# X blocks issued by ScalarE, projection weights a head ahead in three parts, shared DRAM rows, twelve closing row tiles

## The diff under test

Four things are changed.

1. ScalarE issues the X blocks, at the start of the unit behind the one in which the slot's last block was used up; SyncE issues transposes alone.
2. The weights of head h + 2 are loaded during head h, in three parts at units 4, 12 and 20, into the slot that the projection of head h left. Before, those of head h + 1 came whole at unit 1 of head h.
3. `OTK` and `XB` are no DRAM tensors of their own any more: they are the first 24 of the 31 blocks of `XS`, and only the last 7 blocks are filled with zeros. Rows of `XS` that no token is written to then hold old values; what comes of them is never gathered.
4. The closing stage has 12 slots for its row tiles, where it had 8. The 40 shared gate and up groups that are left for this stage are spread over the 28 first tiles (one or two each), where they stood two to a tile in the first 20.

```diff
-fFF = [(30080 + 2048 * i) // 2 for i in range(8)]
+fFF = [(30080 + 2048 * i) // 2 for i in range(10)] + [(58752 + 2048 * i) // 2 for i in range(2)]
...
+    E["OTK"] = E["XS"][0:2 * T, :].rearrange("(t r) o -> t (r o)", r=2)
+    E["XB"] = E["XS"][2 * T:3 * T, :].rearrange("(p r) o -> p (r o)", r=2)
...
+def scalar_x(e, c, s, b):
+    ab, af = views(c)
+    if b >= 2:
+        e.wait_ge(s["pj_mm"], 6 * (b - 1))
+    e.dma_start(out=ab(bX[b % 2], 2048), in_=c.E["XB"][128 * (b % 16):128 * (b % 16) + 128, :]
+                ).then_inc(s["ld_xa%d" % (b % 2)], 16)
...
 def scalar_attn(e, c, s):
...
     for u in range(NU + 5):
+        while u < NU and b < 16 * (H - 1) and block_unit(b - 2) < u:
+            e.wait_ge(s["s_mm"], 8 * u + 1)
+            scalar_x(e, c, s, b)
+            b += 1
...
 def sync_attn(e, c, s):
...
-        while b < 16 * (H - 1) and block_unit(b - 2) < u:
-            sync_x(e, c, s, b)
-            b += 1
         e.wait_ge(s["comb"], u + 1)
...
-    if u % 8 == 4 and u // 8 < NB:
-        b = u // 8
+    if u % 32 == 30 and u // 32 < NB - 3 * T // BS:
+        b = 3 * T // BS + u // 32
...
-        if qt == 1 and 1 <= h < H - 1:
-            e.wait_ge(s["pj_mm"], 96 * h)
-            e.dma_start(out=ab(bW[(h + 1) % 2], 6144), in_=E["WH"][128 * (h + 1):128 * (h + 2), :]
-                        ).then_inc(s["ld_w%d" % ((h + 1) % 2)], 16)
+        if qt in (4, 12, 20) and h < H - 2:
+            i = qt // 8
+            if h >= 1:
+                e.wait_ge(s["pj_mm"], 96 * h)
+            e.dma_start(out=ab(bW[h % 2] + 2048 * i, 2048), in_=E["WH"][128 * (h + 2):128 * (h + 3), 2048 * i:2048 * i + 2048]
+                        ).then_inc(s["ld_w%d" % (h % 2)], 16)
...
+def final_groups(t):
+    return range(min(40, (10 * t + 6) // 7), min(40, (10 * t + 16) // 7))
...
-    for k in range(8):
-        for i in range(4):
-            tensor_down_shared(e, c, s, k, i)
-            if k < 5:
-                tensor_gu(e, c, s, 34 + k, 2 * i)
-                tensor_gu(e, c, s, 34 + k, 2 * i + 1)
+    for t in range(NT):
+        tensor_down_shared(e, c, s, t // 4, t % 4)
+        for g in final_groups(t):
+            tensor_gu(e, c, s, 34 + g // 8, g % 8)
...
 def gpsimd_final_load(e, c, s, t):
     ab, af = views(c)
-    if t >= 8:
-        e.wait_ge(s["out%d" % (t % 8)], 16 * (t // 8))
...
+    if t >= 12:
+        e.wait_ge(s["out%d" % (t % 12)], 16 * (t // 12))
```

More of the change, by code:

```diff
@@ L109 @@
     "s_ev", "ld_f0", "ld_f1", "ld_f2", "ld_f3", "ld_f4", "ld_f5", "ld_f6", "ld_f7",
+    "ld_f8", "ld_f9", "ld_f10", "ld_f11",
     "ld_ya0", "ld_ya1", "ld_ya2", "ld_ya3", "ld_yb0", "ld_yb1", "ld_yb2", "ld_yb3",
     "y1_add", "y2_add", "f_st", "f_ag", "f_var", "f_ln", "f_rstd", "f_norm",
-    "out0", "out1", "out2", "out3", "out4", "out5", "out6", "out7",
+    "out0", "out1", "out2", "out3", "out4", "out5", "out6", "out7", "out8", "out9", "out10", "out11",
 )
@@ L132, in build_program @@
     E["Y"] = dt("Y", [T, D], F32, kind="ExternalOutput").ap()
-    for n, s, d in (("XB", [16 * 128, 2048], BF16), ("OTK", [T, 2048], BF16), ("X1F", [T, D], F32), ("X1B", [T, D], BF16),
+    for n, s, d in (("X1F", [T, D], F32), ("X1B", [T, D], BF16),
                     ("WG", [NE * 128, 4096], BF16), ("WU", [NE * 128, 4096], BF16), ("WD", [NE * 128, 4096], BF16),
@@ L386, in tensor_attn @@
                     if g == 0:
-                        e.wait_ge(s["ld_w%d" % ((h + 1) % 2)], 16 * ((h + 1) // 2 + 1))
+                        e.wait_ge(s["ld_w%d" % ((h + 1) % 2)], 16 + 48 * ((h + 1) // 2))
                     if g % 6 == 0:
@@ L392, in tensor_attn @@
                     proj_group(e, c, c.PJ[G % 2], bW[(h + 1) % 2], bX[b % 2], g % 6).then_inc(s["pj_mm"], 1)
+def scalar_x(e, c, s, b):
[4 more added lines that the diff above has]
+                ).then_inc(s["ld_xa%d" % (b % 2)], 16)
 def scalar_attn(e, c, s):
     ab, af = views(c)
+    e.wait_ge(s["xb_out"], 16 * 8)
+    scalar_x(e, c, s, 0)
+    scalar_x(e, c, s, 1)
+    b = 2
     for u in range(NU + 5):
+        while u < NU and b < 16 * (H - 1) and block_unit(b - 2) < u:
+            e.wait_ge(s["s_mm"], 8 * u + 1)
+            scalar_x(e, c, s, b)
+            b += 1
         for i in range(8):
@@ L492, in vector_attn @@
                                        ).then_inc(s["otm"], 1)
[L495 to L500, removed]
 def sync_attn(e, c, s):
@@ L505, in sync_attn @@
     e.wait_ge(s["xb_out"], 16 * 8)
-    sync_x(e, c, s, 0)
-    sync_x(e, c, s, 1)
-    b = 2
     for u in range(NU):
-        while b < 16 * (H - 1) and block_unit(b - 2) < u:
-            sync_x(e, c, s, b)
-            b += 1
         e.wait_ge(s["comb"], u + 1)
@@ L854, in scalar_ffn @@
     for k in range(8):
-        if k < 5:
-            for f in range(8):
-                scalar_silu(e, c, s, gu_n(34 + k, f))
+        for t in range(4 * k, 4 * k + 4):
+            for g in final_groups(t):
+                scalar_silu(e, c, s, gu_n(34 + g // 8, g % 8))
         e.wait_ge(s["f_var"], 4 * k + 4)
@@ L1010, in vector_final_norm @@
     k = t // 4
-    f = fFF[t % 8]
+    f = fFF[t % 12]
     if t % 4 == 0:
@@ L1019, in vector_final @@
     ab, af = views(c)
-    f, st, d = fFF[t % 8], fS2[t % 8], 124 + t
-    e.wait_ge(s["ld_f%d" % (t % 8)], 16 * (t // 8 + 1))
+    f, st, d = fFF[t % 12], fS2[t % 8], 124 + t
+    e.wait_ge(s["ld_f%d" % (t % 12)], 16 * (t // 12 + 1))
     e.wait_ge(s["down_mm"], d + 1)
@@ L1065, in vector_ffn @@
             vector_hmul(e, c, s, 3 + b, f)
[L1066 to L1071, removed]
+    for t in range(NT):
+        vector_final(e, c, s, t)
+        for g in final_groups(t):
+            vector_hmul(e, c, s, 34 + g // 8, g % 8)
     for t in range(28, 32):
@@ L1102, in gpsimd_final_load @@
     ab, af = views(c)
-    if t >= 8:
-        e.wait_ge(s["out%d" % (t % 8)], 16 * (t // 8))
-    e.dma_start(out=af(fFF[t % 8], 1024), in_=c.E["X1F"][128 * t:128 * t + 128, :]).then_inc(s["ld_f%d" % (t % 8)], 16)
+    if t >= 12:
+        e.wait_ge(s["out%d" % (t % 12)], 16 * (t // 12))
+    e.dma_start(out=af(fFF[t % 12], 1024), in_=c.E["X1F"][128 * t:128 * t + 128, :]).then_inc(s["ld_f%d" % (t % 12)], 16)
 def gpsimd_ffn(e, c, s):
@@ L1113, in gpsimd_ffn @@
     e.wait_ge(s["wcast"], 16 * 48)
-    e.wait_ge(s["xs_zero"], 16 * NB)
+    e.wait_ge(s["xs_zero"], 16 * (NB - 3 * T // BS))
     gpsimd_weights(e, c, s, 0)
@@ L1128, in gpsimd_ffn @@
     e.wait_ge(s["down_mm"], 4 * (NB - 2))
-    for t in range(6):
+    for t in range(4):
         gpsimd_final_load(e, c, s, t)
@@ L1134, in gpsimd_ffn @@
         gpsimd_gather(e, c, s, t)
+    gpsimd_final_load(e, c, s, 4)
+    gpsimd_final_load(e, c, s, 5)
     gpsimd_final_load(e, c, s, 6)
@@ L1153, in sync_out @@
     e.wait_ge(s["f_norm"], t + 1)
-    e.dma_start(out=c.E["Y"][128 * t:128 * t + 128, :], in_=af(fFF[t % 8], 1024)).then_inc(s["out%d" % (t % 8)], 16)
+    e.dma_start(out=c.E["Y"][128 * t:128 * t + 128, :], in_=af(fFF[t % 12], 1024)).then_inc(s["out%d" % (t % 12)], 16)
 def sync_ffn(e, c, s):
@@ L1159, in sync_ffn @@
     e.wait_ge(s["disp"], 16 * 64)
-    for q in range(3, 38):
+    for q in range(3, 37):
         sync_xt(e, c, s, q)
-    for t in range(3):
+    sync_out(e, c, s, 0)
+    sync_xt(e, c, s, 37)
+    for t in range(1, 7):
         sync_out(e, c, s, t)
     sync_xt(e, c, s, 38)
-    for t in range(3, NT):
+    for t in range(7, NT):
         sync_out(e, c, s, t)
-    for i in range(8):
-        e.wait_ge(s["out%d" % i], 16 * 4)
+    for i in range(12):
+        e.wait_ge(s["out%d" % i], 16 * len(range(i, NT, 12)))
 def swz(m):
```

## The program it belongs to

```python
# per core: X [4096, 1024]; 8 heads, each with two 128-wide query/key branches and a 256-wide value
Q1, K1, Q2, K2, V = projections of X by Wq, Wk, Wv, head by head
attn = softmax(Q1 @ K1.T * s) - lam * softmax(Q2 @ K2.T * s)
O = rms_norm(attn @ V) * rms_scale * (1 - LAMBDA_INIT)
x = layernorm(X + concat_heads(O) @ Wo.T)
top2 = top_k(softmax(x @ router_w), 2)                    # 16 experts
shared = silu(x @ sgw) * (x @ suw) @ sdw                  # width 1024
routed = sum over top2 of p_e * (silu(x @ g_e) * (x @ u_e) @ d_e)   # width 512
Y = layernorm(x + routed + shared)
```

## Baseline

| what | value |
|---|---|
| time, median of 3 runs | 4704.72 us (4676.14 to 4958.68) |
| the profiled execution's own time | 4722.28 us |
| its span, slowest core | 4720.7 us (cores: 4562.1 to 4720.7) |
| busy TensorE, ScalarE, VectorE, GpSimd | 3937.0, 2483.6, 2125.4, 361.5 us |
| granted TensorE clock, mean of the slowest core | 0.919 |
| exponentials of ScalarE, L411 | 2,048 of 1,023 ns, each with an accumulator read of 203 ns |
| X blocks, 512 KB, issue to landing, median | 4.4 us (112 of them) |
| weight loads of a head, issue to landing, median | 14.0 us (8 of them) |
| zero fills of `XS`, issue to landing, median | 7.7 us (31 of them) |
| busy TensorE in 1200 to 1650 us, in 300 to 750 us | 410.32 us, 368.93 us of 450 |
| granted clock in the same two stretches | 0.97, 0.88 |
| busy TensorE, VectorE in 4400 to 4720 us | 192.26 us, 168.95 us of 320 |

### Profiler output for the unedited kernel

One profiled execution on the slowest core, in us unless ns is written; L12 is line 12 of the kernel. 1 busy time (PEld: TensorE's weight loads), 2 busy tenths in 40 slices (PEclk: granted clock), 3 DMA queues, 4 the chain that ended last, 5 costly groups with the idle time before them and its releaser, 6 DMA issues.

```text
span 4720.7 us, 71262 instructions; the slowest of 8 cores (4562.1 to 4720.7 us)
## 1 busy us (share of the span) xinstructions
PE 3937.0 (83%) x24231; PEld 2357.3 (50%) x24231; DVE 2125.4 (45%) x4039; ACT 2483.6 (53%) x4712; POOL 361.5 (8%) x456
## 2 busy tenths in 40 slices
PE   7889589879899998978949887976783999999873
PEld 6556356556666665656626653442331444444331
DVE  1555355555555655555535554642340111113555
ACT  2767467767777776766737777941110232332110
POOL 0000000000000000000000000000005111111111
PEclk9999788989999999989979998998896999999986
DMA  8777976877788886796897778989966799885433
GB/s 180 139 150 149 118 135 141 154 143 144 147 169 158 160 167 141 156 143 140 171 88 153 146 145 160 175 140 165 206 160 233 193 253 258 252 250 172 129 114 136
DMA packets 1398147, 770.86 MB, mean 163 GB/s; under 512 B 1316498, under 2 KB 1316660, under 8 KB 1382324
## 3 DMA queue, kind: packets, MB, share of 16 engines
q1 hardware_dynamic: 1335828, 437.40, 51.9%
q0 software_dynamic: 45600, 296.39, 25.1%
q10 hardware_dynamic: 16368, 32.51, 2.2%
HBM read 403.47 MB, written 196.08 MB: 127 GB/s over the span
## 4 chain that ended last, share of the span: by engine, by line
PE 48%; DMA 17%; SPq 11%; DVE 9%; ACT 5%; another core or an unknown queue 5%; issue 4%; POOL 0%; DVEq 0%; ACTq 0%; POOLq 0%
PE PS L370 11%; PE PS L379 10%; PE PS L252 8%; DMA AB<-XB 7%; SPq L516 7%; DMA AB<-AB 5%; PE PS L740 5%; PE PS L729 5%; ACT AB L411 5%; PE PS L763 5%; SPq L689 3%; PE PS L255 3%; DVE AB L440 3%; DMA AB<-YS,AB 2%
## 5 line engine op out<-in xcount | busy, mean ns | idle before, releaser
L411 ACT ACTIVATE AB<-PS 128x1024 bf16<-128x1024 f32 x2048 | 2072.9, 1023 | 844.2 <-PE PS L370 614.2
L379 PE MATMUL PS<-AB 128*128 128x256 bf16 x8192 | 1266.7, 279 | 209.3 <-DMA AB<-AB 206.6
L370 PE MATMUL PS<-AB 128*128 128x512 bf16 x4096 | 1261.1, 390 | 37.4 <-ACT AB L411 18.1
L379 PEld LDWEIGHTS PS<-AB 128*128 128x128 bf16 x8192 | 816.9, 100 | 781.7 <-issue 290.8
L252 PE MATMUL PS<-AB 128*128 128x256 bf16 x4096 | 558.5, 284 | 197.6 <-DMA AB<-XB 196.9
L464 DVE CAST AB<-PS 128x256 bf16<-128x256 f32 x672 | 283.3, 422 | 811.8 <-PE PS L252 660.8
L440 DVE TENSOR_TENSOR AB<-AB 128x4096 bf16<-128x4096 bf16 x256 | 584.4, 2283 | 5.9 <-DVE AB L434 0.5
L252 PEld LDWEIGHTS PS<-AB 128*128 128x128 bf16 x4096 | 412.2, 102 | 271.9 <-issue 211.2
L370 PEld LDWEIGHTS PS<-AB 128*128 128x128 bf16 x4096 | 367.5, 100 | 240.2 <-issue 196.3
L822 ACT ACTIVATE AB<-PS 128x512 bf16<-128x512 f32 x188 | 112.2, 597 | 644.8 <-PE PS L729 433.2
L881 DVE TENSOR_TENSOR AB<-AB,PS 128x512 bf16<-128x512 bf16 x188 | 127.4, 687 | 695.3 <-PE PS L740 589.6
(11 more groups left out here) (128 smaller groups left out, 1871.4 us busy)
## 6 DMA issues: line engine op xcount, KB each, us to landing
AB<-XB SPq DMA_DIRECT2D x112, 512.0 KB, 4.4
YS<-AB ACTq DMA_DIRECT2D x31, 1024.0 KB, 12.4
WG<-gw POOLq DMA_DIRECT2D x16, 1024.0 KB, 9.6
OTK<-AB POOLq DMA_DIRECT2D x64, 256.0 KB, 3.6
WU<-uw POOLq DMA_DIRECT2D x16, 1024.0 KB, 9.4
WD<-dw POOLq DMA_DIRECT2D x16, 1024.0 KB, 9.8
AB<-XN POOLq DMA_DIRECT2D x32, 512.0 KB, 11.0
X1F<-AB SPq DMA_DIRECT2D x32, 512.0 KB, 5.7
```

The costliest lines, as they stand in the source:

```text
L370: mm = e.matmul(c.SP[br][:, 512 * b:512 * b + 512], ab(bQ[h % 2] + 4096 * br + 128 * qt, 128), ab(bK[h % 2] + 4096 * br + k0 + 512 * b, 51 ...
L379: mm = e.matmul(c.OV[v % 2], ab(bPT[v % 3] + 128 * kt, 128), ab(bV[(v // 32) % 2] + 256 * kt, 256), start=(kt == 0), stop=(kt == 31))
L411: e.activation(ab(dst + 1024 * j, 1024), c.SP[br], AF.Exp, scale=SCALE, accum_out=af(fD[u % 2] + 4 * br + j, 1)).then_inc(s["exps"], 1)
```

## Forecast, written ahead of the run

The prediction took TensorE as attention's busiest engine, idle mostly for DMA, with ScalarE's 2,511 us limiting further shrinking, and TensorE and VectorE alternating as the closing stage's limit. 4,705 - 170 - 140 - 95 = 4,300 us, range 4,190 to 4,420.

## On the chip

Change in run time: -9.2%.

The changed kernel is faster: 0.9076 of the time before, 95% interval 0.8956 to 0.9197. Its runs took 4,241.48 and 4,279.91 us, those of the kernel before 4,676.14, 4,701.85 and 4,704.72 us.

The account below looks back on a forecast made before the run.

Parts of the forecast that it names:

- X blocks wait about 5 us behind a transpose's issue, 170 of 197 us go: In attention: X blocks wait behind a transpose SyncE is issuing; with ScalarE issuing them, 170 of TensorE's 197 us wait go.
- 140 of the 207 us of waits for transposes go with the weight load: In attention: long transpose waits come at each head's weight load; three parts and fewer zero fills take 140 of 207 us.
- Nothing counted for the clock: In attention: shorter waits should lift the granted clock, but ScalarE's 2,511 of roughly 3,010 us leave little room; nothing more counted.
- Closing stage 95 us: In the closing stage: twelve slots take the store VectorE's gathers wait behind (151.7 us) off the path; 95 us gained.
- The strongest way to a slower kernel, 5 us of ScalarE for each X block: In attention: 112 X issues each hold ScalarE about 5 us, 560 us more, some 4,860 us in all; chance of slower 0.02.
- The sum, 405 us and 4,300 us: Whole kernel: gains of 170, 140 and 95 us, together 405, taken from 4,705 us, give 4,300 us.

## Afterwards

### Why the prediction came out right, and where it was off

The main cause of the gain of 9.2% is that X blocks no longer wait in SyncE's in-order queue behind transposes. With ScalarE issuing them and nothing else changed, attention shortened by 176 us (median of eight cores, 2,957 to 2,781), and TensorE's wait for X blocks went from 189 us to none. The closing stage is next with 119 us by itself, the weights a head ahead in three parts give 100 us by themselves, and the shared rows with fewer zero fills 55 us, of which some 20 may be chance. The three parts in attention add up to 331 us where the whole change gave 319.

- *X blocks wait about 5 us behind a transpose's issue, 170 of 197 us go.* Right in kind, and all 197 us went. But the issue was less than half of the delay. In the median an X block went out 11.7 us behind the start of its unit: for 6.2 us the transpose ahead of it in SyncE's queue had not begun, since VectorE was still to combine its unit, and for 5.0 us it was being issued. From ScalarE the block goes out after 0.73 us, and its issue costs that engine 0.33 us. Which of the two delays was worth more no run separates, nor was SyncE run with the block ahead of the transpose in its own queue. The Trainium skill's page "DMA: Bandwidth & Descriptors", section "Issuing engines are not separate DMA queues", says that issuing from several engines saves only the sequencer's time for the issue, usually small beside the transfer. The trace agrees that the transfer itself gains nothing (the blocks land after 4.7 us, 4.4 before) and not with the rest: the issue ahead of a block, 5.0 us, cost more than the block's own landing, and the place in the queue 6.2 us more.
- *140 of the 207 us of waits for transposes go with the weight load.* Mis-sized: 78 us went on the slowest core (206.6 to 128.4). The weights in parts alone did better, down to a median of 90 us from 171, but the X blocks alone raised these waits to 244 us. The prediction priced each wait by itself; part of what one wait gave came back in the other. How is not shown; a transpose landed 0.8 us later in the median once ScalarE issued the X blocks alone (8.2 us, 7.4 before). Nor were the long waits alike in every head: on the slowest core's chain they were 52 and 63 us in the two heads where a 1 MB cast went out 7 us ahead of the whole load, and 12 to 35 us in the four others.
- *Nothing counted for the clock.* This is the step that failed, and by luck it paid for the one before it. The prediction named the effect and set it at zero, because ScalarE's exponentials and their reads, 2,511 us, were said to leave no room. That bound adds up times that overlap: a read runs partly beside an exponential, and ScalarE was busy for only 2,151 us of attention before and 2,148 us after. Attention ended at 2,666 us on the slowest core. The granted clock there rose from 0.92 to 0.98, and the same matmuls were 80 us shorter. The Trainium skill's page "TensorE: Matmul & The Clock Gate", section "What's actually happening", says that the slow clock is the resting state and activity releases it. The trace agrees: matmuls right behind a 4.02 us wait took 1.06 us at a granted clock of 0.61 and 0.60 us some microseconds later, and attention had a clock of 0.92 with 404 us of these two waits, 0.95 with 297 us (X blocks by ScalarE alone) and with 299 us (weights in parts alone), and 0.98 with 128 us.
- *Closing stage 95 us.* It was 119 us (402 to 283). The mechanism was right: with twelve slots the load no longer waits for a store four tiles back, and VectorE's wait for gathers fell from 151.7 to 6.0 us. GpSimd's own wait for stores fell from 274.9 to 77.8 us, and none of these was longer than 5.1 us any more. The term was too small because TensorE alone sets the pace afterwards, busy 250.6 of 281.5 us, and the two engines lose little to each other. With the slots but without the spreading the stage took 302 us.
- *The strongest way to a slower kernel, 5 us of ScalarE for each X block.* It did not come: 0.33 us each, 37 us over all 112.
- *The sum, 405 us and 4,300 us.* Against what was measured on the slowest cores and, for the closing stage, in the medians, the terms missed by +27 (X blocks), -62 (transposes), +80 (clock) and +24 us (closing stage), together about 70 us too little. The runs, 4,241 and 4,280 us, lie under the forecast by 20 to 59 us and in its range. That the time came so near is in part luck, since the miss of the transposes and that of the clock have opposite signs.

### What to carry to other kernels

Look at how long each issue holds its queue, and at what the issue ahead waits for itself, not only at how long a transfer takes to land: a small load that others wait for does not belong behind a 1 MB transpose (5.0 us of issue here, after 6.2 us until its input was there), and an engine whose queue spends 0.33 us on it can take it even when that engine is busy for 81% of the stage. When a wait is taken away, the next one on the same loop can grow (171 to 244 us here); and read the clock beside the waits, since shorter waits gave 80 us here that no wait accounts for. In a ring of buffers, count how many tiles back the store is that a load has to wait for; four was too few here and eight enough.

### What was not expected of the hardware

In the kernel before, two of the six whole weight loads in attention went out 7 us behind a 1 MB cast. Beside these two the issue of a transpose on another queue took 28.7 and 59.4 us, where 5.0 us is the median, and that of an X block on SyncE up to 15.2 us, where 0.5 is. These two loads landed after 60 and 71 us, the four others after 14 us, and beside those the longest issue of a transpose was 10.1 to 32.5 us. A cast near by is not enough: in the run with the whole load a head ahead, two loads 0.5 us behind a cast landed after 17 and 18 us. With the parts, the longest beside one of them was 22.1 us in the changed kernel and 19.4 us with the parts alone. The longest of all were then 28.7 and 31.6 us: both stand beside the 4 MB load of the output projection's weights, sent 0.5 us behind a cast, which is in all these kernels (32.8 us before). A run that keeps the whole load and moves the cast away from it was not made, and what holds the queue in these microseconds the traces do not show.
